# Moving operand sums, roundings, an adapter load and a rank-16 part in a three-stage Strassen-type FP32 kernel

## The edit

Operand 4's sums stay behind product (0,6), and its rounding and split move behind (1,6). Operand 7 is prepared one product later and operand 3 one product later. The sums of weight operand 5 in DOWN, and of (1,6) in the other stages, are made one step later. In the opening the first half of operand 5 is split ahead of the sum of its second half. The ranks are split at (0,3) and the first adapter weights at (2,1). In OUT the transposes of the logits go behind product (2,1). In DOWN the first group's rank-16 part moves from the end of the first duo to behind the head of the second; the adapter load is issued behind two more loads of down weights; the adapters' rounding and two activation sums (`make_t`) come later; and a load of a group's operands waits for the rank-16 part before it.

```diff
-        at += [("LOGITS", 1, 0)] + products((2, 1))
+        at += products((2, 1)) + [("LOGITS", 1, 0)]
...
-            if g == 0 and duo == 0:
-                at += head(1, 2) + both(5, 6, 7, 4, 3) + [("L", g, 0)]
+            if g == 0 and duo == 1:
+                at += head(1, 2) + [("L", g, 0)] + both(5, 6, 7, 4, 3)
...
-def sum_schedule(steps):
+def sum_schedule(stage, steps):
...
-            if behind and (p, j) not in made and number.get(behind, -1) <= n:
+            close = j == 5 if stage == DOWN else (p, j) == (1, 6)
+            if behind and (not close or (p, j) == steps[n + 1]) and (p, j) not in made and number.get(behind, -1) <= n:
...
-PREPARE = ({(0, 2): 6, (1, 2): 7, (0, 6): 4, (1, 6): 3}, {}, {(1, 1): 6, (1, 5): 7, (0, 6): 4, (1, 6): 3})
+SUM_AT = ({(0, 2): 6, (0, 5): 7, (0, 6): 4}, {}, {(1, 1): 6, (0, 2): 7, (0, 6): 4})
+SPLIT_AT = ({(0, 2): 6, (0, 5): 7, (1, 6): 4, (0, 7): 3}, {}, {(1, 1): 6, (0, 2): 7, (1, 6): 4, (0, 7): 3})
...
# load_v, for g > 0
                     sp.wait_ge(product_done, produced(half, DOWN, DUO_PAIRS * g - 1, j))
+                    sp.wait_ge(ldown_done, len(GROUPS) * half + g)
...
# SyncE: the adapter load, its waits with it, is issued behind load_w of pairs 2 and 3
-                for j in (2, 3):
-                    sp.wait_ge(stored[j], stored_no(half, FT // 2 - 2))
-                sp.wait_ge(t_made, made_no(half, FT // 2 - 2, 4))
-                for s in range(SEQ_HALF):
-                    sp.dma_start(ad_raw[:, s, :, :].rearrange("p t r -> p (t r)"), one(a_down, of[s])
-                                 ).then_inc(ad_in, 16)
                 for g in range(LAST_GROUP):
                     load_w(half, DUO_PAIRS * g + 2)
                     load_w(half, DUO_PAIRS * g + 3)
+                    if g == 0:
...
# ScalarE
-                        if (p, j) in PREPARE[GATE]:
-                            round_xs(half, GATE, PREPARE[GATE][(p, j)])
+                        if (p, j) in SPLIT_AT[GATE]:
+                            round_xs(half, GATE, SPLIT_AT[GATE][(p, j)])
...
-                        if at in (9, 16, 45):
-                            round_ad(half, (9, 16, 45).index(at))
+                        if at in (11, 18, 45):
+                            round_ad(half, (11, 18, 45).index(at))
...
# VectorE
+            split_x(0, GATE, 5, 0)
             x_sum(0, GATE, 5, 1)
-            split_xs(0, GATE, 5)
+            split_x(0, GATE, 5, 1)
...
+                        if (p, j) == (1, 6):
+                            split_xs(half, GATE, SPLIT_AT[GATE][(p, j)])
                         if j == 6:
                             take_v(half, GATE, p)
...
-                        if (p, j) in PREPARE[GATE]:
-                            prepare(half, GATE, PREPARE[GATE][(p, j)])
+                        if (p, j) in SUM_AT[GATE]:
+                            x_sums(half, GATE, SUM_AT[GATE][(p, j)])
+                        if (p, j) in SPLIT_AT[GATE] and (p, j) != (1, 6):
+                            split_xs(half, GATE, SPLIT_AT[GATE][(p, j)])
+                        if (p, j) == (0, 3):
+                            split_ranks(half)
                         if (p, j) == (2, 1):
-                            split_ranks(half)
-                        if (p, j) == (1, 3):
                             split_lb(half, 0)
...
-                        if at in (2, 3):
-                            make_t(half, FT // 2 - 2, 6 if at == 2 else 4)
+                        if at in (7, 8):
+                            make_t(half, FT // 2 - 2, 6 if at == 7 else 4)
...
-                        if at in (10, 17, 46):
-                            split_ad(half, (10, 17, 46).index(at))
+                        if at in (12, 19, 46):
+                            split_ad(half, (12, 19, 46).index(at))
```

More of the change, by code:

```diff
@@ L145 @@
 LORAS = len(LORA[GATE]) + len(LORA[OUT])
-SUMS, SUM_ORDER = zip(*(sum_schedule(list(s)) for s in STEP))
+SUMS, SUM_ORDER = zip(*(sum_schedule(st, list(s)) for st, s in enumerate(STEP)))
 assert all(len(order) == 4 * n for order, n in zip(SUM_ORDER, PAIRS))
@@ L754, in _ @@
                     load_w(half, DUO_PAIRS * g + 3)
+                    if g == 0:
+                        for j in (2, 3):
+                            sp.wait_ge(stored[j], stored_no(half, FT // 2 - 2))
+                        sp.wait_ge(t_made, made_no(half, FT // 2 - 2, 4))
+                        for s in range(SEQ_HALF):
+                            sp.dma_start(ad_raw[:, s, :, :].rearrange("p t r -> p (t r)"), one(a_down, of[s])
+                                         ).then_inc(ad_in, 16)
                     if g + 1 == LAST_GROUP:
@@ L1308, in _ @@
                             round_x(half, OUT, 2, 3)
-                        if (p, j) in PREPARE[OUT]:
-                            round_xs(half, OUT, PREPARE[OUT][(p, j)])
+                        if (p, j) in SPLIT_AT[OUT]:
+                            round_xs(half, OUT, SPLIT_AT[OUT][(p, j)])
                         if (p, j) == (1, 3):
@@ L1462, in x_sums @@
                     x_sum(half, st, j, i)
[L1464 to L1468, removed]
             def take_v(half, st, p):
@@ L1812, in _ @@
                             split_h(half)
+                        if (p, j) == (1, 6):
+                            split_xs(half, OUT, SPLIT_AT[OUT][(p, j)])
                         if j == 6:
@@ L1818, in _ @@
                             split_x(half, OUT, 2, 2 * p + 1)
-                        if (p, j) in PREPARE[OUT]:
-                            prepare(half, OUT, PREPARE[OUT][(p, j)])
+                        if (p, j) in SUM_AT[OUT]:
+                            x_sums(half, OUT, SUM_AT[OUT][(p, j)])
+                        if (p, j) in SPLIT_AT[OUT] and (p, j) != (1, 6):
+                            split_xs(half, OUT, SPLIT_AT[OUT][(p, j)])
                         if (p, j) == (1, 3):
```

## The program it belongs to

```python
# x: (8, 256, 1024); F = 2752; adapters of rank 16 picked per sequence; 8 experts of rank 16, top 2 of 8 per token
gate = x @ W_gate.T + 0.5 * (x @ A_gate[i].T) @ B_gate[i].T
up   = x @ W_up.T   + 0.5 * (x @ A_up[i].T)   @ B_up[i].T
act  = silu(gate) * up
x    = x + act @ W_down.T + 0.5 * (act @ A_down[i].T) @ B_down[i].T
gates = softmax over the two highest of (x @ Wr.T + 5 * one_hot(language))
x    = x + x @ W.T + 2 * sum over experts of gates[e] * (x @ A[e].T) @ B[e].T
```

## Baseline

| | before |
|---|---|
| median of 3 runs | 1617.15 us (1615.44 to 1620.5) |
| the profiled execution's own time | 1620.78 us |
| its span | 1619.1 us |
| TensorE busy | 1584.4 us, 98% |
| VectorE busy | 1168.5 us, 72% |
| ScalarE busy | 668.0 us, 41% |
| granted TensorE clock, mean | 0.996 |
| TensorE / VectorE busy from 20 to 40 us | 15.36 / 19.84 of 20 us |
| TensorE / VectorE busy from 640 to 700 us | 57.70 / 46.26 of 60 us |
| TensorE / VectorE busy from 700 to 790 us | 86.80 / 68.45 of 90 us |

### Its profile

How to read it: one execution, slowest core, us unless ns; L and a number is a source line. 1 busy time by engine, 2 the same in 40 slices (tenths; PEclk the granted TensorE clock), 3 DMA queues, 4 the chain that set the end, 5 groups by cost and what they waited for, 6 DMA issues and landing times. The chain is left out here.

```text
span 1619.1 us, 19938 instructions
## 1 busy us (share of the span) xinstructions
PE 1584.4 (98%) x6904; PEld 1296.9 (80%) x6904; DVE 1168.5 (72%) x1810; ACT 668.0 (41%) x1096; POOL 144.4 (9%) x234
## 2 busy tenths in 40 slices
PE   7999999999999999999999999999999999999999
PEld 5788888888878888777877888888888788877787
DVE  7876666666697968798597666666666979687964
ACT  5643333333352524344365433333335424242532
POOL 4001000000010000000200010000010000000010
PEclk9999999999999999999999999999999999999999
DMA  6335333333455534224632343333335655323243
GB/s 199 102 111 208 107 108 107 108 107 108 153 213 188 182 103 145 91 97 164 132 90 77 107 173 111 110 111 111 108 108 201 217 185 176 88 100 128 93 111 71
DMA packets 99926, 211.01 MB, mean 130 GB/s; under 512 B 9810, under 2 KB 42834, under 8 KB 99826
## 3 DMA queue, kind: packets, MB, share of 16 engines
q1 hardware_dynamic: 79248, 147.48, 27.3%
q0 software_dynamic: 20576, 62.25, 12.5%
q10 hardware_dynamic: 2, 0.00, 0.0%
HBM read 152.54 MB, written 60.03 MB: 131 GB/s over the span
## 5 line engine op out<-in xcount | busy, mean ns | idle before, releaser
L917 PE MATMUL chain<-xv_hi,wv_hi 128*128 128x512 f32 x864 | 341.9, 396 | 21.1 <-ACT xb L1019 11.2
L1355 DVE TENSOR_TENSOR wv_lo<-stage,wv_hi 128x512 fp32r<-128x512 f32 (+1 forms) x312 | 210.4, 676 | 199.8 <-ACT wv_hi L1019 199.1
L917 PE MATMUL chain<-xv_lo,wv_hi 128*128 128x512 f32 x864 | 339.4, 393 | 0.0
L917 PE MATMUL chain<-xv_hi,wv_lo 128*128 128x512 f32 x864 | 339.1, 392 | 0.0
L1019 ACT ACTIVATE wv_hi<-stage 128x512 fp32r<-128x512 f32 (+1 forms) x312 | 192.4, 619 | 339.1 <-PE cd L917 105.8
L1355 DVE TENSOR_TENSOR wv_lo<-sums,wv_hi 128x512 fp32r<-128x512 f32 (+1 forms) x234 | 158.5, 677 | 136.7 <-ACT wv_hi L1019 136.7
L1019 ACT ACTIVATE wv_hi<-sums 128x512 fp32r<-128x512 f32 (+1 forms) x234 | 144.1, 618 | 241.7 <-PE chain L869 95.6
L917 PEld LDWEIGHTS chain<-xv_hi,wv_hi 128*128 128x128 f32 x864 | 163.8, 190 | 60.4 <-ACT xb L1019 14.2
L1019 ACT ACTIVATE xb<-chain 128x512 f32<-128x512 f32 x171 | 101.9, 596 | 221.4 <-PE chain L917 117.7
L917 PEld LDWEIGHTS chain<-xv_hi,wv_lo 128*128 128x128 f32 x864 | 163.9, 190 | 35.0
L917 PEld LDWEIGHTS chain<-xv_lo,wv_hi 128*128 128x128 f32 x864 | 164.2, 190 | 34.1
(11 more groups left out here) (151 smaller groups left out, 2501.9 us busy)
## 6 DMA issues: line engine op xcount, KB each, us to landing
stage<-w_gu SPq DMA_DIRECT2D x85, 512.0 KB, 4.4
xv_lo<-act_dram SPq DMA_DIRECT2D x28, 1024.0 KB, 5.9
act_dram<-xr POOLq DMA_DIRECT2D x92, 256.0 KB, 2.9
stage<-w_down SPq DMA_DIRECT2D x16, 1024.0 KB, 6.3
act_dram<-xb POOLq DMA_DIRECT2D x62, 256.0 KB, 2.3
xv_lo<-act_dram SPq DMA_DIRECT2D x14, 768.0 KB, 4.6
xb<-lb_dram SPq DMA_DIRECT2D x132, 64.0 KB, 4.4
xr<-x_t SPq DMA_DIRECT2D x32, 256.0 KB, 5.4
```

The lines of the kernel that those rows point to most:

```text
L917: mm = nc.tensor.matmul(out_bank, wv[w][:, n % WRING, k * P:(k + 1) * P], x_operand(j, a, k), start=opens and first, stop=last, skip_group ...
L1355: return nc.vector.tensor_tensor(dst, whole, high.bitcast(F32), ALU.subtract)
```

## On the chip

Change in run time: -1.1%.

| | before | after |
|---|---|---|
| median | 1617.91 us (4 runs, 1615.44 to 1620.5) | 1601.83 us (4 runs, 1601.61 to 1602.03) |
| ratio | | 0.9891, 95% interval 0.9878 to 0.9905 |
| the profiled execution's own time, its span | 1620.78, 1619.1 us | 1601.73, 1600.1 us |
| TensorE busy | 1584.4 us | 1578.2 us |
| TensorE's idle time that the profile names, the start included | 31.5 us | 18.5 us |

The change made the kernel 16.1 us faster. Between the two profiled executions the spans differ by 19.0 us. That profiled execution of before was on the slow side of its runs. Beside the idle time the busy time fell too, by 6.2 us: fewer matmuls ran at a low clock.

A forecast was written before the change was run, and what follows sets the result against it. TensorE, busy 98% of the span, was taken as the bound. Gains of 10.5 + 3.4 + 2 + 2 = 18 us, less 4 us for returning waits, gave 1617.15 - 14 = 1603 us, range 1596 to 1612.

The forecast's parts named there:

- The four waits for the copies: First and last stage, one per half: TensorE's waits for ScalarE's chain-bank copies shrink to at most a few tenths, about 10.5 us.
- Slow matmuls behind the waits in OUT: Last stage, both halves: the clock dips behind the copy waits (0.74 and 0.83) go, 1.7 us each, 3.4 us.
- The opening would win 2 us: Opening: one weight sum less and operand 5 split sooner shorten the 2.8 us wait to 1.5; dip counted half.
- DOWN would win 2 us: Down stage: moved products of T and later operand-5 sums free VectorE by 1.2 us before the eviction wait, 1 us per half.
- the rest of its 8.1 us of waits: Down stage: what remains of the 8.1 us beyond the eviction-wait gain should neither cost nor win.
- LOGITS (the transposes of the logits) and the rank splits: Moved transposes of the logits and moved rank splits: claimed to neither cost nor win.
- 4 us would come back in new waits: Around the changed places VectorE is nearly saturated, so some waits return at the next operand or rank part: 4 us off.
- the sum of 18 us: Whole kernel: 10.5 for copies, 3.4 for slow matmuls, 2 for the opening, 2 for DOWN, before 4 us is taken off.
- The way to a slower kernel: Second group: rank-16 part delays operand loads, some 4 us wait per half, clock dips, gains halve: 1622 us; slower 0.05.

## Review

### Why the prediction was right in its time, and which of its steps failed

Forecast was 1603 us (1596 to 1612), measured 1601.83 us. **The main cause of the 16.1 us is the order of ScalarE's work around operand 4.** ScalarE executes in order; before, it waited for VectorE's sums of operand 4 and rounded them, and only then copied the bank that TensorE's next product needed, and TensorE waited 11.2 us for such copies. With nothing but operand 4's rounding (and the split by VectorE that needs it) put back, the changed kernel takes 1616.53 us, only 2.9 us less than before on the same chip. With nothing but operands 4 and 3 moved, the kernel before gets 10.2 us faster. The Trainium skill (PSUM — Partial Sum Buffer, Engine vs sequencer instructions) calls the queues of ScalarE and VectorE strict FIFO; the traces agree: copies started directly behind the rounding that they did not depend on (729.96 before). The second cause is VectorE's order in the DOWN stage, which the prediction had seen only in part. In what follows (0,4) is product 4 of the first pair of weight tiles, and so on.

- **The four waits for the copies would shrink from 11.2 us to a few tenths each, winning 10.5 us.** Right in mechanism, too large in size: 4.2 us is left, so 7.0 us were won. What remains is 0.81 us per half in OUT and 0.78 us in the first half's GATE, for the copy of (0,7), which now stands behind the same rounding. The largest, 1.85 us in the first half's GATE, is new: it is for a copy behind the rounding of operand 7, which the change moved one product later, and with the opening's old order 0.24 us of it is left. The prediction also missed what carries the gain. With operand 4 moved alone in the kernel before, only 6.2 us were won, because operands 4 and 3 were then rounded in one go of 4.03 us ahead of the next copy and product (0,4) waited 2.4 us. With operand 3 moved behind that copy as well it was 10.2 us.
- **Slow matmuls behind the waits in OUT would go, 3.4 us.** Right: matmuls at the lower clock level (1.2 GHz) cost about 1.5 us there in each half before (worked out from the starts of the matmuls), 3.0 us in all, and none run slow there after; the granted clock is 1.00.
- **The opening would win 2 us.** Wrong: start and first GATE together shortened by only 0.8 us, and 0.5 us of that is the wait for copies counted above; 0.3 us is left for the opening itself. The step that failed is that operand 5 split sooner helps. The early split of its first half holds up the sum of the second half, and VectorE then idles for two roundings (0.52 and 1.12 us). The product ahead of which the 2.8 us wait stood, and which was to begin sooner, began at 30.75 us before and at 31.68 us after. With the old order put back, it begins at 29.36 us, the changed kernel takes 1599.68 us and this stretch is 2.3 us shorter, 0.6 us of it by data of x that landed earlier. The slow matmuls of the opening did not go either; they moved from 32 us to about 25 us, behind the new wait of 1.77 us for operand 5's second half.
- **DOWN would win 2 us, and the rest of its 8.1 us of waits would neither cost nor win.** Wrong by 6.8 us: DOWN shortened by 3.4 and 5.4 us. The prediction did not look at what ended the largest of those waits. VectorE stood 2.83 us in a sum of weight operand 5 for a load, with an eviction behind it, and TensorE waited 1.65 and 1.85 us, in one half with about 1.5 us of slow matmuls behind. Making that sum one step later lets the evictions go first; with the sums early again, the two DOWN stages take 3.5 us more. Early in DOWN the prediction was half right. The two sums of T (`make_t`) out of the way free VectorE by 1.2 us, as it said. The later sums of operand 5, which it counted to the same side, do the opposite: with them and without the moved sums of T the wait there grew from 1.19 to 1.78 us, and with both it is 0.58 us.
- **LOGITS (the transposes of the logits) and the rank splits would neither cost nor win.** True of the kernel before, where nothing waits for them, and wrong for this change: once operands 4 and 3 were out of the way, TensorE waited 3.1 us for the first adapter weights and 2.3 us ahead of the logits' transposes. The changed kernel, which has these moves, has neither wait. That these moves and no other part remove them is read from the traces and was not run by itself.
- **4 us would come back in new waits.** Of the sum of 18 us, 5.6 us did not come: 3.5 us of the copies, 1.7 us of the opening and 0.4 us of slow matmuls. But DOWN gave 6.8 us more. By these terms (7.0 + 3.0 + 0.3 + 8.8) the two profiled executions differ by 19.1 us, the 16.1 us being the distance of the medians. That the forecast of 14 us came so near is partly luck, as the misses cancel.
- **The way to a slower kernel, late loads for the second group,** did not occur: no wait of TensorE in DOWN after the change is over 0.58 us.

### What to carry to other kernels

On engines that execute in order, ask of every instruction that must wait what stands behind it: an operation that waits for another engine or a load belongs behind the bank copies and evictions that TensorE needs next, and moved one place it may only hold up the next copy. A place with no wait today can still need a move, since it waits once TensorE arrives 3 us sooner. Starting the first half of an operand sooner is a loss where it delays the sum of the second half, for which the same chain of three engines still has to run.

### What the runs showed of the hardware

The clock does not fall behind every wait of the same length. With operand 4's rounding put back, the granted clock was 0.50 over 4 us behind 3.55 us of waiting, and 1.00 behind 3.53 us at the same product of the other half, in the same execution. It also fell behind waits as short as 1.85 us (before, in DOWN: 0.57 from 1462 to 1466 us) and 1.77 us (after, in the opening, with a wait of 1.00 us three microseconds ahead: 0.59 from 24 to 28 us). Each fall cost some 1.4 to 2.7 us, worked out from the starts of the matmuls behind it.

The kernel before spread over 5 us (1615.44 to 1620.5) and the kernel after, with most such waits gone, over 0.4 us. In the 20 executions of the kernel before beside the experiments the mean granted clock goes with the time: 0.999 in the two shortest (1615.63 and 1615.83 us), 0.993 and 0.994 in the four longest (1622.07 to 1623.44 us). So the spread goes with the falls; nothing was changed to make them come or stay away.
